# Expert weights copied to fixed buffers, a score copy order changed in the masked cross attention, and the self layers' scale product cut into column parts

## The diff under test

There are three parts and a small one.

Masked cross attention (`L.masked`): ScalarE copies its half of the previous sequence's turned scores after two banks of exponentials, not after four. VectorE makes the copies of its half before the statistics of the next tile's norm, and adds the value bias before it writes the normed tile.

Self attention, both layers: the scale product, four matmuls of 128 x 128 weights and 64 columns, becomes sixteen of 128 x 32 weights, each writing 32 partitions.

First mixture: VectorE copies the two weight matrices of a tile's expert (128 x 512 float32 each) to one of two fixed buffers, so the registers move from TensorE to VectorE. The first product swaps its operands and writes the hidden rows already turned: eight matmuls of 128 columns for a pair in place of four of 256. The turning of the hidden rows on TensorE and its copy on VectorE go.

The start of the masked cross attention orders three small GpSimd steps anew.

```diff
 # cross_scalar, tile
         exps(b, 0, range(2))
         if L.masked and not (first and L.early):
             key(b + 1, 1)
+        if not first and L.masked:
+            second_turns(b - 1)
         exps(b, 0, range(2, PG))
-        if not first:
+        if not first and not L.masked:
             second_turns(b - 1)
 # cross_vector, tile
-        if not last:
+        if not last and not L.masked:
             norm_stats(t + 1)
         if not first:
             first_turns(b - 1)
-        if not last:
+        if not last and L.masked:
+            norm_stats(t + 1)
+        if not last and not L.masked:
             norm_out(t + 1)
         if not (first and L.early):
             value(b, 0)
+        if not last and L.masked:
+            norm_out(t + 1)
 # cross_gpsimd, start
         load_rows(0)
+        drop_keys(0, 0)
         load_rows(1)
-        drop_keys(0, 0)
+    rstd(0)
+    if L.early:
+        pool.wait_ge(m.norm.y_ready, L.ys + 1)
         drop_keys(1, 1)
-    rstd(0)
 # self_tensor, scale_rows
             for g in range(DC):
-                nc.tensor.matmul(m.bank[bank][:, g * D + P:g * D + P + S],
-                                 m.inv_rows[:, c, g * P:(g + 1) * P], m.fold[:, :], start=True, stop=True)
+                for j in range(PG):
+                    p = g * PG + j
+                    nc.tensor.matmul(m.bank[bank][32 * j:32 * j + 32, g * D + P:g * D + P + S],
+                                     m.inv_rows[:, c, 32 * p:32 * p + 32], m.fold[:, :], start=True, stop=True)
 # mix0_tensor
-    def hidden(i, odd, expert):
+    def hidden(i, odd):
+        pe.wait_ge(s.weights_ready, i + 1)
         pe.wait_ge(s.xT_ready, i + 1)
-        for d in range(DC):
-            last = nc.tensor.matmul(m.bank[2 + odd][:, 0:D], m.yT[:, odd, d, :], m.w1[:, bass.ds(expert, 1), d, :],
-                                    start=d == 0, stop=d == DC - 1)
+        for f in range(DC):
+            for d in range(DC):
+                last = nc.tensor.matmul(m.bank[2 + odd][:, f * P:(f + 1) * P], m.w_tile[:, odd, 0, d, f * P:(f + 1) * P],
+                                        m.yT[:, odd, d, :], start=d == 0, stop=d == DC - 1)
         last.then_inc(s.h_in_psum, 1)
-    def turn_hidden(i, odd):
+    def out(i, odd, first=False):
         pe.wait_ge(s.gelu_done, i + 1)
-        for f in range(DC):
-            last = nc.tensor.transpose(m.scores[:, odd * 512 + f * P:odd * 512 + (f + 1) * P],
-                                       m.h0[:, odd, f * P:(f + 1) * P], m.ident[:, :])
-        last.then_inc(s.hT_in_psum, 1)
...
+        for f in range(DC):
+            last = nc.tensor.matmul(m.scores[:, odd * 512:odd * 512 + D], m.hT[:, odd, f, :],
+                                    m.w_tile[:, odd, 1, f, :], start=f == 0, stop=f == DC - 1)
+        last.then_inc(s.out_in_psum, 1)
+
+    def pair(i, slot, first=False, ahead=2, second=True):
+        hidden(i, 0)
         if second:
-            b = nc.tensor.value_load(m.expert_of[0:1, bass.ds(i + 1, 1)], min_val=0, max_val=E8 - 1)
-            if not first:
-                pe.wait_ge(s.out_ready, i)
-            hidden(i + 1, 1, b)
-        turn_hidden(i, 0)
+            hidden(i + 1, 1)
         if ahead > 0:
             turn_rows(i + 2, (slot + 2) % 4)
         if ahead > 1:
             turn_rows(i + 3, (slot + 3) % 4)
+        out(i, 0, first)
         if second:
-            turn_hidden(i + 1, 1)
-        out(i, 0, a)
-        if second:
-            out(i + 1, 1, b)
+            out(i + 1, 1, first)
 # mix0_scalar: the gelu writes hT in place of h0
-        nc.scalar.activation(m.h0[:, odd, :], m.bank[2 + odd][:, 0:D], ACT.Gelu).then_inc(s.gelu_done, 1)
+        nc.scalar.activation(m.hT[:, odd, :, :], m.bank[2 + odd][:, 0:D], ACT.Gelu).then_inc(s.gelu_done, 1)
 # mix0_vector
-    def turned(i, odd):
-        dve.wait_ge(s.hT_in_psum, i + 1)
-        nc.vector.tensor_copy(m.hT[:, odd, :, :], m.scores[:, odd * 512:odd * 512 + D]).then_inc(s.hT_ready, 1)
+    def experts(i, some=slice(0, 4)):
+
+        nc.vector.load(expert_regs, m.expert_of[0:1, bass.ds(i + 2, 4)])
+        return [nc.vector.snap(reg, min_val=0, max_val=E8 - 1) for reg in expert_regs[some]]
+
+    def weights(odd, expert):
+
+        nc.vector.tensor_copy(m.w_tile[:, odd, 0, :, :], m.w1[:, bass.ds(expert, 1), :, :])
+        nc.vector.tensor_copy(m.w_tile[:, odd, 1, :, :],
+                              m.w2[:, bass.ds(expert, 1), :, :]).then_inc(s.weights_ready, 1)
...
+    def four(i, e, first=False):
+        for slot in range(4):
+            out(i + slot, slot, first)
+            weights(slot % 2, e[slot])
```

More of the change, by code:

```diff
@@ L1129 @@
         "gathered0", "gathered1", "gathered2", "gathered3", "xT_in_psum", "xT_ready", "h_in_psum", "gelu_done",
-        "hT_in_psum", "hT_ready", "out_in_psum", "out_ready", "stored0", "stored1", "stored2", "stored3",
+        "weights_ready", "out_in_psum", "out_ready", "stored0", "stored1", "stored2", "stored3",
         "y_stored0", "y_stored1", "y_stored2", "y_stored3"]
@@ L1194, in mix0_route_vector @@
     link(v.tensor_reduce(m.tile_expert[:, :], reached, AX_X, ALU.add))
-    v.tensor_scalar(m.expert_of[:, :], m.tile_expert[:, :], float(E8 - 1), None, ALU.min).then_inc(s.experts_ready, 1)
+    v.tensor_scalar(m.expert_of[:, 2:2 + MA], m.tile_expert[:, :], float(E8 - 1), None, ALU.min).then_inc(s.experts_ready, 1)
     dve.wait_ge(s.lists_in_psum, 1)
@@ L1230, in turn_rows @@
         last.then_inc(s.xT_in_psum, 1)
-    def hidden(i, odd, expert):
+    def hidden(i, odd):
+        pe.wait_ge(s.weights_ready, i + 1)
         pe.wait_ge(s.xT_ready, i + 1)
-        for d in range(DC):
-            last = nc.tensor.matmul(m.bank[2 + odd][:, 0:D], m.yT[:, odd, d, :], m.w1[:, bass.ds(expert, 1), d, :],
-                                    start=d == 0, stop=d == DC - 1)
+        for f in range(DC):
+            for d in range(DC):
+                last = nc.tensor.matmul(m.bank[2 + odd][:, f * P:(f + 1) * P], m.w_tile[:, odd, 0, d, f * P:(f + 1) * P],
+                                        m.yT[:, odd, d, :], start=d == 0, stop=d == DC - 1)
         last.then_inc(s.h_in_psum, 1)
-    def turn_hidden(i, odd):
+    def out(i, odd, first=False):
         pe.wait_ge(s.gelu_done, i + 1)
+        if not first:
+            pe.wait_ge(s.out_ready, i - 1)
         for f in range(DC):
-            last = nc.tensor.transpose(m.scores[:, odd * 512 + f * P:odd * 512 + (f + 1) * P],
-                                       m.h0[:, odd, f * P:(f + 1) * P], m.ident[:, :])
-        last.then_inc(s.hT_in_psum, 1)
-    def out(i, odd, expert):
-        pe.wait_ge(s.hT_ready, i + 1)
-        for f in range(DC):
-            last = nc.tensor.matmul(m.scores[:, (2 + odd) * 512:(2 + odd) * 512 + D], m.hT[:, odd, f, :],
-                                    m.w2[:, bass.ds(expert, 1), f, :], start=f == 0, stop=f == DC - 1)
+            last = nc.tensor.matmul(m.scores[:, odd * 512:odd * 512 + D], m.hT[:, odd, f, :],
+                                    m.w_tile[:, odd, 1, f, :], start=f == 0, stop=f == DC - 1)
         last.then_inc(s.out_in_psum, 1)
     def pair(i, slot, first=False, ahead=2, second=True):
-        a = nc.tensor.value_load(m.expert_of[0:1, bass.ds(i, 1)], min_val=0, max_val=E8 - 1)
-        if not first:
-            pe.wait_ge(s.out_ready, i - 1)
-        hidden(i, 0, a)
+        hidden(i, 0)
         if second:
-            b = nc.tensor.value_load(m.expert_of[0:1, bass.ds(i + 1, 1)], min_val=0, max_val=E8 - 1)
-            if not first:
-                pe.wait_ge(s.out_ready, i)
-            hidden(i + 1, 1, b)
-        turn_hidden(i, 0)
+            hidden(i + 1, 1)
         if ahead > 0:
@@ L1277, in mix0_tensor @@
     turn_rows(1, 1)
-    pe.wait_ge(L.experts_loaded, 32)
-    pe.wait_ge(s.experts_ready, 1)
     pair(0, 0, first=True)
@@ L1318, in mix0_vector @@
     stored = [s.stored0, s.stored1, s.stored2, s.stored3]
-    def turned(i, odd):
-        dve.wait_ge(s.hT_in_psum, i + 1)
-        nc.vector.tensor_copy(m.hT[:, odd, :, :], m.scores[:, odd * 512:odd * 512 + D]).then_inc(s.hT_ready, 1)
+    expert_regs = [nc.vector.alloc_register(f"expert{k}") for k in range(4)]
+    def experts(i, some=slice(0, 4)):
[5 more added lines that the diff above has]
+                              m.w2[:, bass.ds(expert, 1), :, :]).then_inc(s.weights_ready, 1)
     def out(i, slot, first=False):
@@ L1328, in out @@
         odd = slot % 2
[L1329 to L1341, removed]
-    with dve.Fori(1, MT // 4) as n:
[L1343 to L1346, removed]
+        nc.vector.tensor_copy(m.og[:, slot, :], m.scores[:, odd * 512:odd * 512 + D]).then_inc(s.out_ready, 1)
+    def four(i, e, first=False):
+        for slot in range(4):
+            out(i + slot, slot, first)
+            weights(slot % 2, e[slot])
+    dve.wait_ge(L.experts_loaded, 32)
+    dve.wait_ge(s.experts_ready, 1)
+    e = experts(-2, slice(2, 4))
+    weights(0, e[0])
+    weights(1, e[1])
```

(13 more changed lines are left out.)

## The program it belongs to

```python
x = x + cross0(norm(x), ctx)                # no mask
x = x + self0(norm(x))                      # 64 x 64 scores for each sequence and head
x = x + experts0(norm(x))                   # each token goes to its best 2 of 8 experts:
                                            #   gelu(row @ w1[e].T) @ w2[e].T, times its gate
x = x + cross1(norm(x), ctx, mask, pad)     # scores + src_mask; padded keys dropped
x = x + self1(norm(x))                      # causal
x = x + experts1(norm(x))                   # each expert takes its 256 best tokens

# in every attention
attn = softmax(Q @ K.T / sqrt(16))          # over the keys
out = (attn @ V) @ Wo + bo
```

## Where the time went without the edit

| | |
|---|---|
| time before, median of 3 runs | 1342.11 us (1341.28 to 1346.63) |
| time of the profiled execution | 1341.38 us |
| its span | 1339.3 us |
| mean granted TensorE clock | 0.927 of full speed |
| TensorE matmul busy | 1123.2 us, 84% |
| VectorE busy | 811.2 us, 61% |
| ScalarE busy | 706.3 us, 53% |
| GpSimd busy | 434.5 us, 32% |

### Profiler output for the unedited kernel

How to read it: one execution, slowest core, us unless ns; L and a number is a source line. 1 busy time by engine, 2 the same in 40 slices (tenths; PEclk the granted TensorE clock), 3 DMA queues, 4 the chain that set the end, 5 groups by cost and what they waited for, 6 DMA issues and landing times.

```text
span 1339.3 us, 33996 instructions
## 1 busy us (share of the span) xinstructions
PE 1123.2 (84%) x11446; PEld 914.1 (68%) x11447; DVE 811.2 (61%) x2724; ACT 706.3 (53%) x2799; POOL 434.5 (32%) x550
## 2 busy tenths in 40 slices
PE   7999999995999748996988988889689987139996
PEld 5888888874888526774777777777577773028885
DVE  5677777762676562333777778787457773783300
ACT  5676666661989522222666566556378882002231
POOL 1221121214666204333545445443233321012331
PEclk9999999997999878997999999999899996559998
DMA  6341101101000013332222122124000002102562
GB/s 223 111 170 31 31 23 31 32 3 32 2 1 1 21 44 90 106 90 83 63 58 66 61 68 63 55 78 149 1 1 2 0 2 95 33 16 88 170 200 31
DMA packets 49716, 81.34 MB, mean 61 GB/s; under 512 B 7504, under 2 KB 39536, under 8 KB 46704
## 3 DMA queue, kind: packets, MB, share of 16 engines
q1 hardware_dynamic: 43168, 66.87, 15.3%
q0 software_dynamic: 6480, 13.57, 4.3%
HBM read 66.79 MB, written 13.63 MB: 60 GB/s over the span
## 4 chain that ended last, share of the span: by engine, by line
PE 49%; ACT 16%; DVE 14%; issue 14%; POOL 4%; DMA 1%; DVEq 0%; POOLq 0%; ACTq 0%
ACT sb_probs L353 11%; PE aux L1619 4%; PE aux L248 4%; PE scores L1630 4%; PE aux L207 4%; PE aux L1235 3%; PE scores L235 3%; PE scores L221 3%; PE scores L1249 3%; PE aux L262 2%; PE aux L200 2%; DVE sb_probs L445 2%; ACT sb_probs L813 1%; PE aux L191 1%; PE aux L711 1%
## 5 line engine op out<-in xcount | busy, mean ns | idle before, releaser
L353 ACT ACTIVATE sb_probs<-sb_probs,sb_neg_max 128x256 f32<-128x256 f32 x256 | 126.8, 498 | 90.3 <-DVE sb_neg_max L451 90.3
L353 ACT ACTIVATE sb_probs<-scores,sb_neg_max 128x256 f32<-128x256 f32 x256 | 118.1, 485 | 57.8 <-DVE sb_neg_max L436 57.8
L566 POOL TENSOR_TENSOR sb_inv_rows<-sb_inv_sum,sb_shapes 128x256 f32<-128x256 f32 x64 | 39.5, 616 | 319.0 <-DVE sb_inv_sum L479 319.0
L235 PE MATMUL scores<-sb_shapes,sb_probs 128*128 128x128 f32 x1024 | 132.8, 276 | 7.5 <-ACT sb_probs L353 7.2
L235 PEld LDWEIGHTS scores<-sb_shapes,sb_probs 128*128 128x128 f32 x1024 | 114.4, 140 | 26.1 <-ACT sb_probs L353 16.0
L207 PE MATMUL aux<-sb_proj,sb_ctx_slots 128*128 128x256 f32 x512 | 131.4, 380 | 0.0
L200 PE MATMUL aux<-sb_ctx_slots,sb_proj 128*128 128x256 f32 x512 | 126.5, 391 | 0.0
L200 PEld LDWEIGHTS aux<-sb_ctx_slots,sb_proj 128*128 128x128 f32 x512 | 94.1, 193 | 20.9 <-issue 10.3
L462 DVE COPY sb_pT<-scores 128x512 f32<-128x512 f32 x128 | 82.5, 685 | 40.2 <-PE scores L235 40.2
L248 PE MATMUL aux<-sb_pT,sb_V 128*32 128x128 f32 x2048 | 73.5, 279 | 33.4 <-ACT sb_pT L361 17.3
L207 PEld LDWEIGHTS aux<-sb_proj,sb_ctx_slots 128*128 128x128 f32 x512 | 92.3, 190 | 10.6 <-issue 0.7
(11 more groups left out here) (228 smaller groups left out, 2548.6 us busy)
## 6 DMA issues: line engine op xcount, KB each, us to landing
sb_ctx_slots<-in_ctxT SPq DMA_DIRECT2D x64, 256.0 KB, 3.5
sb_w<-in_mix_w SPq DMA_DIRECT2D x16, 1024.0 KB, 6.9
sb_keep_drop<-mask_rows SPq DMA_DIRECT2D x32, 256.0 KB, 3.7
o_rows<-sb_pT SPq DMA_DIRECT2D x39, 128.0 KB, 2.6
sb_w<-in_mix_w SPq DMA_DIRECT2D x2, 2048.0 KB, 8.2
sb_proj<-in_proj SPq DMA_DIRECT2D x3, 1024.0 KB, 5.5
y_rows<-sb_y SPq DMA_DIRECT2D x16, 128.0 KB, 1.7
y_rows<-sb_z SPq DMA_DIRECT2D x16, 128.0 KB, 1.7
```

The costliest lines, as they stand in the source:

```text
L235: last = nc.tensor.transpose(m.scores[:, r * 512 + n * P:r * 512 + (n + 1) * P], m.probs[:, c, 2 * r + j, k * P:(k + 1) * P], m.ident[:, :])
L353: last = nc.scalar.activation(m.probs[:, c, p, :], source, ACT.Exp, bias=m.neg_max[:, c, 2 * j + g:2 * j + g + 1], accum_out=m.row_sum[:, ...
```

## A guess before measuring

The prediction took the masked cross attention to be set by a loop through all engines, not by one. It summed 1342 - 18 - 6 + 3 = 1321, less 1 for the cross attention's start: 1320 us, range 1303 to 1337.

## Measured

Faster: a run takes 3.7% less time than it did.

The changed kernel took 1293.76 us (median of 4 runs, 1291.89 to 1297.07), the kernel before 1343.68 us (median of 4) beside it: ratio 0.9633, with a 95% interval of 0.9604 to 0.9661.

What follows compares the result with a forecast made beforehand.

Steps and rivals of the forecast that it cites:

- 18 us in place of some 20: Masked cross attention: copies moved earlier bring later work about 1.5 us forward; some 20 us over 15 tiles, taken as 18.
- 3 us of loss: First mixture: turning of hidden rows goes, but TensorE waits for weight copies; near half the PSUM price, 3 us lost.
- the price of the new pair of tiles: First mixture: a pair takes 6.4 us at the PSUM copy price of 1.29 us, 5.2 at half, against 5.2 now.
- The condition about the copies: First mixture: skill text gives a double rate for one source with both ends in SBUF; no profile row shows it.
- where 23 were forecast: First mixture: with two copies of 512 at the full PSUM price of 1.29 us, 23 us lost in all.
- 0.75 to 0.8 us: Self attentions: scale product in x32 column parts takes 0.75 to 0.8 us a tile, against 1.08.
- 4 us to the first layer: Self attentions: shorter scale product saves 4 us in the first layer, where TensorE is 97% busy.
- 2 to the second: Self attentions: shorter scale product saves 2 us in the second layer.
- 0.25 were forecast: Self attentions: the scale product in column parts saves about 0.25 us a tile.
- 1 us forecast: Start of the cross attention: 1 us less.

## Review

### Why the prediction was too cautious

**The main cause of the gain** is a wait taken off a loop through all engines in the masked cross attention. ScalarE's copies of the turned scores stood behind two banks of exponentials, and the next product, context and maxima hung on them. The period of two tiles fell from 40.65 to 37.58 us, and the stretch from the second tile to the last from 285.74 to 262.95 us: 22.8 of the 49.9 us. With ScalarE's order alone put back in the changed kernel, that stretch took 285.74 us again, and the whole kernel 1322.67 us instead of 1293.76. With VectorE's order alone put back it took 269.75 us. So ScalarE's copy is the later one: moving VectorE's alone only moved the wait (2.01 us before the second half), and it is worth 6.8 us once ScalarE's is early.

**Cross attention: mechanism right, price cut down without a row.** The forecast read from TensorE's two waits for the copies that a tile would be 1.5 us shorter, and it was. It then took 18 us in place of some 20, because TensorE was near 90% busy. TensorE went from 193.95 to 208.63 us busy in 220 (95%), and the gain came whole: here a share of busy time below 100% was no argument against a gain that the waits showed. About 1.5 of the 22.8 us the forecast had no term for. In each of the five kernels with ScalarE's old order one tile took about 1.5 us more than its like (22.1 us in place of 20.6) while the granted clock fell to half; in the three with the new order none did. Why is open.

**Mixture: wrong side, and the largest miss.** The forecast was 3 us of loss; the mixture and the routing before it gained 9.7. The step that failed is the price of the new pair of tiles: 5.2 us with weight copies at half the PSUM price, as long as the old pair, and 6.4 us at the full price. The copies were short (0.33 us from start to start), and the pair took 4.70 us; with copies made to cost the full price it took 5.72. Both are 0.5 to 0.7 us below the forecast, while the difference between them, 1.0 us, is near the 1.2 forecast.

The forecast had no term for the registers. TensorE loaded the expert's number and addressed the weights by register, and this cost 0.7 us a pair: in the kernel before with the weights read at a fixed address instead, and the turning kept, a pair took 4.52 us and the kernel 1328.41 us against 1344.23. In the old profile most of it was counted as busy: from its start to that of the next train, the first product of a pair took 2.06 us (556.22 to 558.28) or 2.26 (561.50 to 563.76), against 1.79 at the fixed address. So the gain of the mixture is the move of the registers off TensorE. The turning that went, 0.48 us a pair, didn't quite pay for the new form: 0.32 us of wait for the copies, 0.26 of longer first products and 0.07 of second ones.

The condition about the copies was right, and it mattered. With two-source operations of the same data (1.28 us for both matrices) the kernel took 1314.24 us, 20.5 more than the changed kernel. Against the kernel before, the tiles of the mixture lost 11.0 us at that price, where 23 were forecast.

**Self attentions: one term far too small.** The scale product in column parts was expected at 0.75 to 0.8 us and took 0.65, in place of 1.08. The forecast gave 4 us to the first layer, since TensorE was busiest there, and 2 to the second; it was the other way round.

In the first layer the stretch got 3.4 us shorter, but a middle tile only 0.15 us (7.60 us in three kernels with the full-width product, 7.45 to 7.46 in five with column parts; 0.25 were forecast). 1.9 of the 3.4 us are the last two tiles, where the granted clock differs from kernel to kernel with either form: they took 15.46 us before and 13.54 after, but also 13.90 in a kernel with the full-width product and 15.00 in one with column parts. So near 4 is in part luck.

In the second layer the stage got 11.0 us shorter. Steady tiles gave 5.0: from the second to the fifteenth turning of the probabilities it took 102.63 us in place of 107.66, or 0.39 us a tile. TensorE waits there 0.68 us for VectorE's copy of the turned probabilities just before the train (before the change, at 995.48 us), so nearly all of the 0.43 us comes off the period. The other 6 us are the stage's ends (about 2 in the first tile, 4 behind the fifteenth), where the granted clock is different. The windows view of the kernel before, after the first scale product and at the end (columns: stretch, its length, busy time of PE, PEld, DVE, ACT and POOL, granted clock, DMA share, GB/s):

```profile
986.50:992.00 5.50, 5.50 (x84) 4.96 (x83) 1.97 (x7) 3.52 (x19) 1.76 (x3) 0.69 0.01 3
1103.00:1118.00 15.00, 10.78 (x96) 9.07 (x97) 7.14 (x24) 4.82 (x27) 1.71 (x2) 0.52 0.06 19
```

The same places after (the second stretch is 10 us long, not 15; over the last 15 us of the stage the clock was 0.89):

```profile
947.00:952.50 5.50, 5.50 (x101) 5.02 (x95) 3.65 (x10) 5.05 (x25) 2.37 (x4) 1.00 0.01 3
1057.00:1067.00 10.00, 5.98 (x140) 4.50 (x140) 5.79 (x18) 4.26 (x24) 1.71 (x2) 0.83 0.06 20
```

With only the column parts put into the old kernel the stage took 125.55 us, against 125.41 with the whole change and 136.45 without, so these 6 us belong to this part too. So it was in all eight kernels: 136.45 to 136.48 us in the three kernels with the full-width product, 125.35 to 126.03 in the five with column parts. The forecast had no term for the clock.

**Start of the cross attention:** 1 us forecast, 1.8 us found, and the kernel with the mixture's part alone, which lacks the new start, did not have it (16.45 us from the last evacuation to the first q copy, against 15.92 before and 14.11 after).

### What to carry to other kernels

Where a matmul's operand is addressed by a register, its extra time can hide inside TensorE's busy time; compare the train of records with one of the same shape at a fixed address, and if it is longer, let an idle engine fetch the data to a fixed buffer. Price that copy first: here one-source copies within SBUF paid, and two-source operations at about twice their time did not. When two engines feed one consumer, find which arrives last before moving either, and expect nothing from the earlier one alone. Don't discount a gain that the waits show only because an engine is 90% busy: here it came whole.

### What the runs showed of the hardware

- VectorE copied 512 float32 in each partition from SBUF to SBUF in 0.33 us from start to start (0.41 for those of a pair's second tile), and took 1.28 us for two two-source operations of the same size. This agrees with the Trainium skill, "VectorE: DVE Perf Modes", section "What auto-detection actually checks", which gives the two-port double rate to a single source with both ends in SBUF (and outermost dimensions that are both even or equal).
- Register loads and register addresses on TensorE cost 0.7 us for a pair of tiles (four first and four second products of the program, 5.2 against 4.52 us). How much of it are the loads and how much the addresses was not told apart.
- In self attention 1, the clock after the first scale product depended on its form. After an idle time of 1.53 us and a full-width scale product TensorE fell to the lower level (1.2 GHz; granted clock 0.69 in the stretch, the next sixteen records 3.39 us); after the same idle time and sixteen column parts it stayed at 2.4 GHz (1.00, 2.05 us). From the first turn of probabilities to the second it took 10.13 us in three kernels of the first kind and 8.12 to 8.14 in five of the second. Whether the form of the matmuls or the 0.42 us that they are shorter does it was not told apart.
